# A layer norm's statistics moved from VectorE to ScalarE, search rounds over a prefix, a maximum written negated

### What does this kernel compute?

```python
# gnn: A is adj, X = layernorm(x)
mask = A != 0
scores = where(mask, -arange(N), -inf)
vals, idx = top_k(scores, 25)
agg = max over the 25 rows X[idx]          # floored at 0 where degree <= 25
x = x + relu(concat([X, agg]) @ W + b)
# ffn: y = layernorm(x)
sw = softmax((y @ W_x.T + b_x) @ W_slice.T / temp)   # 8 heads x 64 slices
st = sum over nodes of fx * sw / (sum of sw + 1e-5)  # slice tokens
ot = hydra(st)                                       # small two-way scan per batch
x = x + (ot spread back by sw) @ out_w.T + out_b
```

### What does the change do?

Three edits. The layer norm of the next batch's rows no longer takes mean and variance from VectorE (two instructions there per tile): ScalarE sums the row while copying it, makes the negated mean, sums the squares of x minus mean, and goes on as before with logarithm, exponential and the scaled copy, seven instructions where it had five. In ScalarE's order this norm stands behind the mask of tile n+5, no longer ahead of the copy `h_t` that feeds the graph layer's matmuls. The rounds of the search by column look only at the candidates that can hold the next eight: the first 64, 128, 192 and 208 columns. The head maximum is written negated by the reduction itself, without a drain and a second instruction.

```diff
-        head_max = sb("head_max", [P, H])
...
-        stats1 = sb("stats1", [P, 2, 6])
-        mv1 = sb("mv1", [P, 2, 2])
+        moments1 = sb("moments1", [P, 4])
...
-        ln1_var_ready = sem("ln1_var_ready")
...
 
         @block.vector
         def _(v):
-            def ln1_stats(s, loads):
-                v.wait_ge(lnx_landed[s], 16 * loads)
-                v.bn_stats(stats1[:, s, :], ln_x[:, s, :])
-                v.drain()
-                v.bn_aggr(mv1[:, s, :], stats1[:, s, :]).then_inc(ln1_var_ready, 1)
-
             def make_keys(m):
 
                 v.wait_ge(bits_psum, m + 1)
...
 
                 for r in range(TOP // 8):
                     v.drain()
-                    for best, values in jobs:
-                        v.max(best[:, 8 * r:8 * r + 8], values)
+                    for best, values, reach in jobs:
+                        v.max(best[:, 8 * r:8 * r + 8], values[:, 0:reach[r]])
                     if r < TOP // 8 - 1:
                         v.drain()
-                        for best, values in jobs:
-                            v.match_replace(values, best[:, 8 * r:8 * r + 8], values, 0.0)
-
-            by_segment = (top_keys, keys[:, :])
-            by_column = (first, cand[:, :, :].rearrange("p s e -> p (s e)"))
+                        for best, values, reach in jobs:
+                            part = values[:, 0:reach[r]]
+                            v.match_replace(part, best[:, 8 * r:8 * r + 8], part, 0.0)
+
+            by_segment = (top_keys, keys[:, :], [NSEG] * (TOP // 8))
+            by_column = (first, cand[:, :, :].rearrange("p s e -> p (s e)"),
+                         [min(8 * (r + 1), CAND) * SEG for r in range(TOP // 8)])
 
             def unpack_segments():
 
...
-            v.sem_inc(ln1_var_ready, TILES)
...
 
             def head_maxima(m):
                 v.wait_ge(logits_psum, m + 1)
-                v.tensor_reduce(head_max[:, :], bank[5][:, :].rearrange("p (h g) -> p h g", h=H), AX_X, ALU.max)
-                v.drain()
-                v.tensor_scalar(head_neg[:, :], head_max[:, :], -1.0, None, ALU.mult).then_inc(max_ready, 1)
+                v.tensor_reduce(head_neg[:, :], bank[5][:, :].rearrange("p (h g) -> p h g", h=H), AX_X, ALU.max,
+                                negate=True).then_inc(max_ready, 1)
 
             def slice_weights(m):
                 v.wait_ge(exp_ready, m + 1)
...
 
                     if exists(n - 1):
                         head_maxima(n - 1)
-                    for slot, q in to_normalise(p, s, prepare):
-                        ln1_stats(slot, q + 1)
-
                     if exists(n + 4):
                         make_keys(n + 4)
                     if exists(n + 2):
...
 
             def normalise1(m, s, q):
                 act.wait_ge(table_stored[s], 16 * (q + 1))
-                act.wait_ge(ln1_var_ready, m + 1)
-                normalise(ln_out[:, s, :], ln_x[:, s, :], mv1[:, s, :], rstd1, normed_ready)
+                act.wait_ge(lnx_landed[s], 16 * (q + 1))
+                nc.scalar.activation(ln_out[:, s, :], ln_x[:, s, :], ACT.Copy, accum_out=moments1[:, 0:1])
+                act.drain()
+                nc.scalar.activation(moments1[:, 1:2], moments1[:, 0:1], ACT.Copy, scale=-1.0 / C)
+                act.drain()
+                nc.scalar.activation(ln_out[:, s, :], ln_x[:, s, :], ACT.Square, bias=moments1[:, 1:2],
+                                     accum_out=moments1[:, 2:3])
+                act.drain()
+                nc.scalar.activation(rstd1[:, 0:1], moments1[:, 2:3], ACT.Ln, scale=1.0 / C, bias=eps_col[:, 0:1])
+                act.drain()
+                nc.scalar.activation(rstd1[:, 1:2], rstd1[:, 0:1], ACT.Exp, scale=-0.5)
+                act.drain()
+                nc.scalar.activation(rstd1[:, 3:4], moments1[:, 1:2], ACT.Identity, scale=rstd1[:, 1:2])
+                act.drain()
+                nc.scalar.activation(ln_out[:, s, :], ln_x[:, s, :], ACT.Identity, scale=rstd1[:, 1:2],
+                                     bias=rstd1[:, 3:4]).then_inc(normed_ready, 1)
 
             def make_mask(m):
 
...
                         mix_steps(b, i, s, 0)
                     if exists(n - 1):
                         exponentials(n - 1)
-                    for slot, q in to_normalise(p, s, prepare):
-                        normalise1(2 * q + slot, slot, q)
                     act.wait_ge(h_psum, n + 1)
                     nc.scalar.activation(h_t[:, :, :], bank[3][:, :].rearrange("p (m c) -> p m c", m=4), ACT.Copy
                                          ).then_inc(h_ready, 1)
                     if exists(n + 5):
                         make_mask(n + 5)
+                    for slot, q in to_normalise(p, s, prepare):
+                        normalise1(2 * q + slot, slot, q)
                     if mixing:
                         mix_steps(b, i, s, 1)
                     if exists(n - 1):
```

### Where does the old version spend its time?

The page is one execution under the profiler, slowest core; times in us unless marked ns, Lnnn a source line. Parts: engine busy times, 40 slices in busy tenths (PEclk is TensorE's granted clock), DMA queues, the critical chain, the costliest instruction groups (busy, mean ns, idle before and its releaser), DMA issues.

```text
span 4218.2 us, 39686 instructions
## 1 busy us (share of the span) xinstructions
PE 2493.0 (59%) x7792; PEld 1395.0 (33%) x7792; DVE 3102.7 (74%) x5765; ACT 1705.5 (40%) x4940; POOL 3068.0 (73%) x3252
## 2 busy tenths in 40 slices
PE   2444445655567556675566655666556655667677
PEld 1222222322334233342333332333233432334335
DVE  6766768867788767787778877878768877678643
ACT  3443443443444443444444443444434444334220
POOL 6777777777777777777777777777777777777740
PEclk7667666677777777677677777767777776777777
DMA  7555555555556565556555565556555565555532
GB/s 238 172 172 166 164 168 166 164 184 186 174 177 197 179 195 177 175 184 194 174 187 181 183 202 172 177 174 198 189 186 175 176 200 177 180 165 180 177 117 82
DMA packets 342740, 747.27 MB, mean 177 GB/s; under 512 B 73195, under 2 KB 189551, under 8 KB 326128
## 3 DMA queue, kind: packets, MB, share of 16 engines
q0 software_dynamic: 153600, 419.64, 33.2%
q1 hardware_dynamic: 170480, 291.64, 20.1%
q10 hardware_dynamic: 18432, 33.56, 2.1%
HBM read 660.67 MB, written 83.89 MB: 177 GB/s over the span
## 4 chain that ended last, share of the span: by engine, by line
POOL 32%; PE 15%; DVE 15%; issue 13%; ACT 10%; DVEq 7%; DMA 4%; ACTq 1%; SPq 1%; POOLq 0%
POOL sb_gathered L571 32%; DVE sb_agg L749 8%; DVEq L751 5%; ACT sb_mask L964 3%; ACT sb_expo L973 3%; DMA sb_gathered<-normed_table,sb_indices 3%; PE bank L1125 2%; PE bank L1197 2%; ACT sb_mask L967 2%; PE bank L1136 1%; PE bank L1270 1%; PE bank L1217 1%; DMA sb_sw_cur<-turned_weights 1%; ACTq L966 1%; PE bank L1254 1%
## 5 line engine op out<-in xcount | busy, mean ns | idle before, releaser
L571 POOL DMA_INDIRECT sb_gathered<-normed_table,sb_indices x3200 | 3056.2, 955 | 994.4 <-issue 987.1
L749 DVE TENSOR_REDUCE sb_agg<-sb_gathered 128x256 f32<-128x6400 f32 x128 | 1402.5, 10957 | 0.0
L1197 PE MATMUL bank<-sb_gnn_w,sb_h_t 128*128 128x256 f32 x1024 | 469.4, 637 | 719.0 <-ACT sb_h_t L1013 719.0
L973 ACT ACTIVATE sb_expo<-bank,sb_head_neg 128x64 f32<-128x64 f32 x1024 | 304.5, 323 | 1447.9 <-DVE sb_head_neg L726 1447.9
L1197 PEld LDWEIGHTS bank<-sb_gnn_w,sb_h_t 128*128 128x128 f32 x1024 | 316.7, 324 | 829.0 <-ACT sb_h_t L1013 761.4
L964 ACT ACTIVATE sb_mask<-sb_adj_t 128x2048 bf16<-128x2048 int32 x128 | 503.1, 3930 | 35.4 <-DMA sb_adj_t<-in_adj 35.4
L1192 PE MATMUL bank<-sb_ident,sb_agg_f 128*128 128x128 f32 x256 | 73.7, 382 | 498.8 <-DVE sb_agg_f L752 498.7
L984 ACT ACTIVATE sb_swt_out<-bank 128x128 f32<-128x128 f32 x512 | 134.4, 277 | 532.6 <-PE bank L1143 532.6
L1146 PE MATMUL bank<-sb_sw,sb_xn 128*128 128x512 f32 x512 | 342.9, 808 | 0.0
L1136 PE MATMUL bank<-sb_mask,sb_pack 128*128 128x256 bf16 x1024 | 190.5, 349 | 218.7 <-ACT sb_mask L967 193.2
L1217 PE MATMUL bank<-sb_wlog,sb_xn_t 128*128 128x512 f32 x512 | 266.5, 645 | 60.6 <-ACT sb_xn_t L1024 60.6
(11 more groups left out here) (198 smaller groups left out, 3637.5 us busy)
## 6 DMA issues: line engine op xcount, KB each, us to landing
sb_adj_t<-in_adj SPq DMA_DIRECT2D x128, 1024.0 KB, 6.6
sb_gathered<-normed_table,sb_indices POOLq DMA_INDIRECT x3200
turned_weights<-sb_swt_out ACTq DMA_DIRECT2D x128, 256.0 KB, 6.1
sb_sw_cur<-turned_weights SPq DMA_DIRECT2D x112, 256.0 KB, 6.7
sb_x_t<-in_x SPq DMA_DIRECT2D x128, 128.0 KB
sb_xn_t<-normed_table SPq DMA_DIRECT2D x128, 128.0 KB, 6.9
x_rows<-sb_x SPq DMA_DIRECT2D x128, 128.0 KB
sb_ln_x<-in_x SPq DMA_DIRECT2D x112, 128.0 KB
```

Source lines behind the costliest of these rows:

```text
L571: pool.indirect_dma_start(out=gathered[:, s, k * C:(k + 1) * C], out_offset=None, in_=tables[own], in_offset=bass.IndirectOffsetOnAxis(ap= ...
L749: v.tensor_reduce(agg[:, :], gathered[:, s, :].rearrange("p (k c) -> p c k", k=S), AX_X, ALU.max).then_inc(gather_free, 1)
L973: last = nc.scalar.activation(expo[:, cols], bank[5][:, cols], ACT.Exp, bias=head_neg[:, h:h + 1], accum_out=head_sum[:, h:h + 1])
L1197: mm(bank[4][:, 0:C], h_t[:, k, :], wg[:, k, :], start=(k == 0), stop=False)
```

### How long did it take before?

| what | us |
|---|---|
| device time, median of 3 | 4218.81 |
| the profiled execution's own time | 4220.01 |
| its span | 4218.2 |
| GpSimd busy | 3068.0 |
| VectorE busy | 3102.7 |
| TensorE busy (matmuls) | 2493.0 |
| ScalarE busy | 1705.5 |
| of VectorE: reduction of the gathered rows, 128 times | 1402.5 |
| first gather begins, last gather begins | 32.70, 4062.50 |

### What did the forecast say?

GpSimd's 3200 gathers, 955 ns each with about 0.30 us between, were taken to set the pace. Only start and end counted: 4218.8 - 0.5 - 1.8 = 4216.5 us, range 4209 to 4222.

### Faster or slower?

About level: a run takes 0.23% less time than it did.

| | before | after |
|---|---|---|
| device time, median | 4218.44 us (12 runs, 4212.2 to 4225.8) | 4207.96 us (12 runs, 4200.0 to 4218.0) |
| profiled execution, its span | 4220.01 us, 4218.2 us | 4204.25 us, 4202.4 us |
| first gather, last gather | 32.70, 4062.50 us | 32.53, 4056.29 us |

The ratio is 0.9977, with a 95% interval of 0.9969 to 0.9986: 9.7 us faster, between 5.9 and 13.1 us. The two profiled executions lie 15.8 us apart, which is more than the medians differ, so single traces have to be read with care here. From the first gather to the last are 4029.80 us before and 4023.76 us after, from there to the end of the span 155.7 and 146.1 us.

The account below looks back on a forecast made before the run.

Parts of the forecast that it names:

- the gathers' part of the sum: From first to last gather, GpSimd runs without a hole, so VectorE's savings only lengthen its 6.75 us wait: no gain.
- rival on the slow side: In mixing tiles, the later norm holds up a tile by 3 us in each of seven batches: near 4238 us; slower 0.08.
- The start: Column search ahead of the first indices: prefixes of 64, 128 and 192 columns, at 1 ns per column, save 0.5 us.
- The end: Behind about 3925 us: head maximum on the path six or seven times, 0.28 us saved each, some 1.8 us.
- The norm: On ScalarE, an estimated 3.5 us in place of 1.7 fits into idle time; head-maximum waits alone are 11.3 us per tile.

### Why was the prediction wrong?

**What it said.** 4216.5 us in a range of 4209 to 4222, with 0.81 on a change of under 0.2%. Measured: 4207.96 us, a ratio of 0.9977, so 0.23% faster and 1 us below the range. The direction was right, the size was a quarter of the measured one: 2.3 us forecast, 9.7 us (5.9 to 13.1) measured.

**Main cause of the gain.** Shown is which edits make it: the head maximum written negated and the narrower search rounds, which shorten VectorE's turn per tile by about 0.3 and 0.5 us. With these two edits alone, and the norm left as it was, the kernel took 4207.17 us against 4218.50 (11.0 us faster, 7.2 to 14.8), as much as the whole change. The norm with its statistics on ScalarE and behind the mask, made alone, gave 4216.92 us against 4217.76, no difference that can be measured (4.6 us faster to 3.8 slower). The maximum alone was worth 5.1 us (1.3 to 8.9), the search alone 2.5 us (6.7 faster to 1.7 slower). That it is VectorE's time as such is supported from both sides: a 3.35 us reciprocal less per batch made the kernel before 5.5 us faster (1.7 to 9.3), a 0.69 us multiply more per tile made it 16.0 us slower (10.1 to 21.9). The norm's edit takes some 0.6 us per tile from VectorE too and gave nothing; it also moved the norm behind the mask, and the statistics moved without that weren't run.

**The step that failed.** "From the first, at 32.70 us, to the last, near 4063 us, they run without a hole", and what the change takes from VectorE there "only lengthens that wait": the gathers' part of the sum was put at nothing. The gathers do set the pace, and in the one profiled execution of the kernel before there was no hole. But from the first gather to the last the trace after is 6.0 us shorter (4029.80 to 4023.76), and not by less waiting (GpSimd's idle time around the gathers is 994.4 and 994.2 us): the gathers themselves took 6.0 us less. A VectorE off the path reaches them in two ways. The first I had used only as a rival on the slow side, the second I had not thought of, and both stood at nothing in the sum.

- *Stops: GpSimd waits for a reduction that comes too late to free its buffer.* In the mixing tiles the reduction that frees a gather buffer ends only shortly ahead of the gather that needs it. In the trace before, the tightest such gather began 0.96 us behind the reduction's end, and gathers that did stop began 0.83 to 0.85 us behind it, so 0.1 us was left. Other kernels with the same mixing steps went over that edge: 6.3 us of stops in all with only the search changed (2.5 of them near the start, at the third tile), 9.5 us with only the norm changed. Those two traces come from the slowest execution of their kernels, so an average run has less than they show, and how much is open. The kernel with the multiply of the slice weights done twice had 4.7 us of stops in the fastest of its six runs. Whether an average run of the kernel before has stops wasn't shown: taking the 3.35 us reciprocal out of one mixing tile per batch made it 5.5 us faster, but in the two traces that gain isn't in stops (0.1 us before, 1.0 us without the reciprocal).
- *Stretched gathers.* A gather that begins while VectorE multiplies two SBUF operands waits for the multiply's end. Before, 30.2 us of the gathers' busy time were such stretches, by this and other VectorE instructions, hidden in a mean of 955 ns; after, 24.1 us. In the four traces with the narrow search the sum is 23.2 to 26.6 us, in the four with the wide one 25.4 to 30.2 us, so about 3.4 us by the means (25.0 and 28.4), though the groups overlap and chance has a share. Why the narrow search shifts the multiply to a kinder moment wasn't shown. That the multiply costs gathers time was: done twice, it made 82 gathers late by 23.4 us in place of 52 by 15.3, and the kernel 16.0 us slower (10.1 to 21.9).

**A row misread.** The rival on the slow side, some 4238 us if the norm holds up a mixing tile, took from the row at 2296.97 us that a gather there starts 0.3 us behind the reduction that frees its buffer. The 0.30 in that row is the usual gap to the gather ahead. The gather is the 23rd of tile 71, and the reduction that ended 0.3 us ahead of it is tile 70's, which frees the buffer of tile 72; that tile's first gather began 4.07 us behind it. The narrow place exists, at tile 54 and its like, but the row didn't show it, and the norm's move alone didn't bring 3 us per batch in an average run (0.4 us faster, 4.6 faster to 3.8 slower).

The Trainium skill, page "SBUF — State Buffer", section "Who interferes with whom", says that a `tensor_tensor` with both inputs in SBUF contends with GpSimd's reads. The trace of the kernel with the multiply done twice agrees: 1.46 us in place of 0.95 for a gather that began just inside such a multiply.

**The start: right.** 0.5 us was forecast from shorter rounds ahead of the first indices. From the first key instruction to the first index write are 9.75 us before (21.71 to 31.46) and 9.23 us after (22.06 to 31.29). The first gather itself came only 0.17 us earlier, since what lies ahead ran 0.35 us later in that execution. In both traces with the narrow search and the norm as before it began at 31.94 us, 0.76 us earlier than before. The 1 ns per column behind the forecast isn't what its two rows give (68 ns for 48 columns, 1.4 ns each); between 64 and 208 columns 1.04 ns each were measured, so the term came out right.

**The end: right mechanism, perhaps too small.** 1.8 us was forecast, from six or seven passes through the head maximum at 0.28 us. The pass measured 0.24 us (0.97 to 0.73 us from the start of the reduction to the first exponential), which makes 1.7 us for seven. From the last gather to the end the traces without the negated maximum needed 149.3 to 155.7 us (mean of 155.7, 152.7, 149.3, 151.3 and 151.4: 152.1; one kernel in this group had the multiply twice), those with it 146.1 to 151.0 us (mean of four: 148.6). The means lie 3.5 us apart, but within either group the traces differ by more than that, so the 1.8 us is neither shown nor refuted. Of the 9.6 us between the two profiled executions of before and after (155.7 and 146.1) 2.0 are TensorE's clock and no work of the change: the last 128 matmuls took 29.91 us at a granted clock of 0.93 before and 27.91 us at 1.00 after.

**The norm: right, for an incomplete reason.** It was said to fit into ScalarE's idle time, at 3.5 us in place of 1.7. From the summing copy's start to the scaled copy's end it took 3.1 us (2103.40 to 2106.51) in a steady tile. What wasn't said: with the norm alone, TensorE's wait for the copy `h_t` ahead of the graph layer fell from 719.0 to 547.3 us, and VectorE's wait for the matmuls of finished tiles rose from 120.3 to 360.8 us. Gain and loss fell mostly into slack, and the loss made a batch's eleventh tile as tight as the seventh, with stops of 1.4 to 3.4 us there in that trace.

**What stays open.** How the 9.7 us divide, and with that by which way most of the gain came. The means above would give 0.5 us at the start, some 3 us of stretches and 2 to 3.5 us at the end, which leaves 2 to 4 us for stops, though none stood in the trace before; only the sum and the edits that cause it are measured, the division rests on one trace per kernel.

**The range.** It was drawn from one profile, and left no room for a gain in the gathers. Twelve runs of the kernel before span 13.6 us, of the kernel after 18.0 us.

### What carries over to other kernels?

A pacing engine without a gap in one trace isn't proof that the engines behind it have slack: look at the least slack at the place where they free its buffers, not at the mean, and compare it with that of gathers that did wait: 0.96 us behind a reduction looked like room, but gathers that stopped began 0.83 to 0.85 us behind theirs. Where so little is left, expect stops in other executions. The releaser that a row names for the usual small gap need not be what frees the buffer: count the tiles. Read the distribution of the pacing instruction's durations: a mean of 955 ns hid 30 us of waiting for another engine, in 143 of 3200 instructions. Where effects are some microseconds in 4200, parts made alone and timed in many runs tell the cause; one trace per kernel doesn't. Even the undisturbed gather differed, 945.6 ns in one trace and 947.2 in another, and that alone is 5 us over 3200 of them.

### What did the runs show of the hardware?

A gather that GpSimd begins while VectorE's 128x512 multiply with two SBUF operands runs is lengthened by what is left of the multiply, less about 0.13 us: with 0.50 us left it took 0.38 us longer, with 0.26 us left 0.13 us longer, with less than 0.13 us left nothing (traces before and after). By when the multiply began in the gather ahead: in its first 0.7 us, the next gather was left alone; 1.0 to 1.1 us into it, the next took 0.38 us more on average; 1.1 to 1.2 us, 0.46 us more. Nine multiplies that began less than 0.05 us ahead of a gather cost it nothing; in the other seven traces 6 of 32 such gathers did wait, one of them the gather at 2012.02 us with the multiply done twice. In the traces before and after a multiply that began inside a gather didn't lengthen that gather itself.

Other instructions with two SBUF operands do the same on a smaller scale and make up most of the other half of the stretches: before, 27 of the 30 gathers that began inside the 128x208 `tensor_tensor` that forms `cand_bit` took 1.0 us or more, 3.4 us together over the usual time. The reduction of the gathered rows doesn't: 1111 gathers began inside it and 757 while VectorE was idle, and none of them took 1.0 us.

A reduction with `negate` took 682 ns, the same as without. The rounds of eight maxima over 64, 128, 192 and 208 columns took 209, 276, 344 and 359 ns, about 1.05 ns per column over a fixed 140 ns; over 256 columns they took 427 ns, 18 more than that line gives.
